# Embedding of a vision-transformer tower: both normalizations from one pass of statistics on PSUM, bias by TensorE, norm weights folded into the attention's weights

**Trace summary.** One profiled execution on the slowest core, in us unless ns is written; L12 is line 12 of the kernel. 1 busy time (PEld: TensorE's weight loads), 2 busy tenths in 40 slices (PEclk: granted clock), 3 DMA queues, 4 the chain that ended last, 5 costly groups with the idle time before them and its releaser, 6 DMA issues. The chain is left out here.

```text
span 2143.6 us, 71723 instructions
## 1 busy us (share of the span) xinstructions
PE 1779.1 (83%) x29315; PEld 1135.4 (53%) x29316; DVE 1334.7 (62%) x2918; ACT 1148.8 (54%) x2338; POOL 1005.0 (47%) x707
## 2 busy tenths in 40 slices
PE   5657777630889999329999999999999999999966
PEld 4435555420778889215555555555555555555544
DVE  7958877760454454575666666666665666656668
ACT  3337767320444444235666666666666666666444
POOL 4510000146000000456777777777777777777521
PEclk9869999855899999659999999999999999999979
DMA  3351000102332221321000000000000000000001
GB/s 118 86 234 68 0 0 0 46 27 93 119 118 87 79 78 50 98 63 33 27 3 27 28 3 27 3 27 28 3 28 3 28 26 5 27 3 3 3 16 46
DMA packets 41111, 94.30 MB, mean 44 GB/s; under 512 B 5980, under 2 KB 23648, under 8 KB 38818
## 3 DMA queue, kind: packets, MB, share of 16 engines
q1 hardware_dynamic: 35700, 77.45, 10.5%
q0 software_dynamic: 4736, 12.85, 1.9%
q10 hardware_dynamic: 432, 0.39, 0.1%
HBM read 58.76 MB, written 31.92 MB: 42 GB/s over the span
## 5 line engine op out<-in xcount | busy, mean ns | idle before, releaser
L1670 PE MATMUL ps_kv<-layer_w_pair,pair 128*128 128x512 f16 x2304 | 545.8, 380 | 0.0
L1600 DVE SCALAR_TENSOR_TENSOR kv<-ps_kv,kv_b 128x512 f32<-128x512 f32 x384 | 265.4, 691 | 380.5 <-PE ps_kv L1670 363.5
L1497 POOL TENSOR_TENSOR kv_pair<-kv,kv_pair 128x1024 f16<-128x1024 f32 x192 | 409.7, 2134 | 136.6 <-ACT kv_pair L1538 136.6
L1670 PEld LDWEIGHTS ps_kv<-layer_w_pair,pair 128*128 128x128 f16 x2304 | 209.4, 98 | 226.7 <-issue 0.6
L1538 ACT ACTIVATE kv_pair<-kv 128x1024 f16<-128x1024 f32 x192 | 200.9, 1047 | 128.6 <-DVE kv L1600 128.6
L1508 POOL TENSOR_TENSOR outer_pair<-outer,outer_pair 128x1024 f16<-128x1024 f32 x96 | 204.8, 2134 | 129.2 <-ACT outer_pair L1568 129.2
L1568 ACT ACTIVATE outer_pair<-outer 128x1024 f16<-128x1024 f32 x96 | 101.5, 1057 | 230.4 <-DVE outer L1619 230.4
L130 PE MATMUL ps_q_or_x<-pair,layer_w_pair 128*128 128x392 f16 x1152 | 213.5, 334 | 7.2 <-PEq L1195 7.2
L130 PE MATMUL ps_q_or_x<-y_pair,layer_w_pair 128*128 128x392 f16 x1152 | 209.7, 332 | 1.2 <-DVE state L1627 1.2
L130 PEld LDWEIGHTS ps_q_or_x<-pair,layer_w_pair 128*128 128x128 f16 x1152 | 111.1, 96 | 102.5 <-DVE layer_w_pair L1374 7.6
L130 PEld LDWEIGHTS ps_q_or_x<-y_pair,layer_w_pair 128*128 128x128 f16 x1152 | 113.4, 99 | 90.8 <-issue 6.5
(11 more groups left out here) (255 smaller groups left out, 3244.7 us busy)
## 6 DMA issues: line engine op xcount, KB each, us to landing
queue<-zeros SPq DMA_DIRECT2D x21, 512.0 KB, 5.9
patches<-in_patches_dram SPq DMA_DIRECT2D x25, 384.0 KB, 3.1
layer_w_raw<-in_qkv_w_dram SPq DMA_DIRECT2D x12, 768.0 KB, 4.2
expert_w_raw<-in_in_w_dram SPq DMA_DIRECT2D x8, 1024.0 KB, 4.9
expert_w_raw<-in_out_w_dram SPq DMA_DIRECT2D x8, 1024.0 KB, 7.4
x_tile<-queue SPq DMA_DIRECT2D x28, 256.0 KB, 2.8
answers<-y_tile SPq DMA_DIRECT2D x27, 256.0 KB, 2.2
answers<-zeros SPq DMA_DIRECT2D x8, 512.0 KB, 6.7
```

The lines of the kernel that those rows point to most:

```text
L1497: pool.tensor_tensor(kv_pair[:, parity, j, LO], kv[:, j], kv_pair[:, parity, j, HI], ALU.subtract).then_inc(kv_split, 1)
L1600: dve.scalar_tensor_tensor(kv[:, j, p % BATCH, :], ps_kv[:, p % 2, :], 1.0 / WS, kv_b[:, s, :], ALU.mult, ALU.add).then_inc(kv_copied, 1)
L1670: mm = pe.matmul(ps_kv[:, p % 2, :], x, w_qkv[:, b, m, D:3 * D], start=(n == 0), stop=(n == len(terms) - 1))
```

**Starting point.**

- time, median of 3 runs: 2145.61 us (2144.24 to 2147.84)
- profiled execution: 2145.3 us, span 2143.6 us
- TensorE busy: 1779.1 us (83% of the span)
- VectorE busy: 1334.7 us (62%)
- ScalarE busy: 1148.8 us (54%)
- GpSimd busy: 1005.0 us (47%)

**Task.**

```python
h = einsum('bnf,df->bnd', patches, W) + b                   # embedding
x0 = (h - mean(h)) / sqrt(var(h) + 1e-5)                    # _layernorm, first normalization
n = (x0 - mean(x0)) / sqrt(var(x0) + 1e-5) * norm_w + norm_b   # attention's own, second
qkv = n @ qkv_w.T + qkv_b
...
h = h + attention(qkv) @ proj_w.T + proj_b + x0
```

**Modification.** The bias becomes a nineteenth matmul in each tile: a matrix of ones against bias rows. The embedded tile stays in PSUM, in one of four banks instead of two. VectorE takes statistics there once, and both inverse deviations follow from the one variance: the first from `var + eps`, the second from `(1 + eps) * var + eps * eps` (in the scaled units of PSUM). ScalarE normalizes with the second, straight from PSUM; VectorE writes `h + x0` to the residual in one pass, which takes GpSimd's addition away. The norm's weight is multiplied into the attention's weights, and its bias is sent through the unscaled weights by six small float32 matmuls and added to the attention's biases. This preparation now lies inside the embedding's block. Patches are held three deep instead of two, the embedding's weights are loaded and split in two halves, and the loops over tiles are written out.

```diff
--- before.py
+++ after.py
@@ -31,6 +31,7 @@
+DEEP, HELD = 3, 4
...
+def attention_constants(nc, ctx, d):
+    def sb(name, shape, dt=F32):
+        return ctx.enter_context(nc.sbuf_tensor(name, shape, dt))
+    def sem(name):
+        return ctx.enter_context(nc.semaphore(name))
+    c = Prepared()
...
+    def sync(sp):
+        sp.dma_start(w_raw[:, :, :], d["qkv0_w"]).then_inc(loaded, 16)
+        sp.dma_start(norm_w[:, :], d["norm_wcol"]).then_inc(loaded, 16)
+        sp.dma_start(norm_b[:, :], d["norm_bcol"]).then_inc(loaded, 16)
+        sp.dma_start(v_raw[:, :], d["qkv0_bcol"]).then_inc(loaded, 16)
+        for row in (0, 32):
+            sp.dma_start(bias_raw[row:row + 1, :], d["qkv0_b"][:, 0:2 * D]).then_inc(loaded, 16)
+    def scalar(act, j):
+        if j == 4:
+            act.wait_ge(loaded, 96)
+            act.activation(norm_ws[:, :], norm_w[:, :], ACT.Copy, scale=WS).then_inc(scaled, 1)
+            act.wait_ge(scaled, 1)
+        if 4 <= j < 4 + DC:
+            k = j - 4
+            act.activation(c.w_pair[:, HI, k, :], w_raw[:, k, :], ACT.Copy, scale=norm_ws[:, k:k + 1]).then_inc(w_hi, 1)
+        if j == 12:
+            act.wait_ge(added, 4)
+            act.activation(c.bias_rows[0:1, :], bias[0:1, :], ACT.Copy, scale=WS)
+            act.activation(bias_hi[32:33, :], bias[32:33, :], ACT.Copy, scale=WS).then_inc(rounded, 1)
+            act.activation(c.v_bs[:, :], v_b[:, :], ACT.Copy, scale=WS)
+    def vector(dve, j):
+        if j == 4:
+            dve.wait_ge(loaded, 96)
+            for k in range(DC):
+                dve.tensor_copy(norm_bs[:, k, :], norm_b[:, k:k + 1].to_broadcast([P, 33])).then_inc(spread, 1)
+            dve.memset(c.bias_rows[:, :], 0.0).then_inc(added, 1)
+        if 6 <= j < 6 + DC:
+            k = j - 6
+            dve.wait_ge(w_hi, k + 1)
+            dve.scalar_tensor_tensor(c.w_pair[:, LO, k, :], w_raw[:, k, :], norm_ws[:, k:k + 1], c.w_pair[:, HI, k, :],
+                                     ALU.mult, ALU.subtract)
+        if j == 10:
+            dve.wait_ge(summed, 1)
+            for row in (0, 32):
+                dve.tensor_tensor(bias[row:row + 1, :], c.ps_b[row:row + 1, :], bias_raw[row:row + 1, :], ALU.add).then_inc(added, 1)
+            dve.tensor_tensor(v_b[:, :], c.ps_v[:, 0:DC], v_raw[:, 4:6], ALU.add).then_inc(added, 1)
+        if j == 14:
+            dve.wait_ge(rounded, 1)
+            dve.scalar_tensor_tensor(c.bias_rows[32:33, :], bias[32:33, :], WS, bias_hi[32:33, :], ALU.mult, ALU.subtract)
+    def tensor(pe, j):
+        if j != 8:
+            return
+        pe.wait_ge(spread, DC)
+        for k in range(DC):
+            pe.matmul(c.ps_b[0:33, :], norm_bs[:, k, :], w_raw[:, k, 0:2 * D], start=(k == 0), stop=(k == DC - 1))
+        for m in range(DC):
+            for k in range(DC):
+                mm = pe.matmul(c.ps_v[:, m:m + 1], w_raw[:, k, 2 * D + m * P:2 * D + (m + 1) * P], norm_bs[:, k, 0:1],
+                               start=(m == 0 and k == 0), stop=(k == DC - 1), skip_group_check=True)
+        mm.then_inc(summed, 1)
+    c.sync, c.scalar, c.vector, c.tensor = sync, scalar, vector, tensor
+    return c
+def embed_and_norm(nc, d, keep, ahead):
...
+        ps_embed = ctx.enter_context(nc.psum_tensor("ps_embed", [P, HELD, 512], F32))
+        ahead.ps_b = ctx.enter_context(nc.psum_tensor("ps_qk_b", [P, 512], F32))
+        ahead.ps_v = ctx.enter_context(nc.psum_tensor("ps_v_b", [P, 512], F32))
...
+        def held(t):
+            return ps_embed[:, t % HELD, 0:D]
+        def mean_var(t):
+            return ps_embed[:, t % HELD, D:D + 2]
+        def unit(t):
+            return ps_embed[:, t % HELD, D + 2:D + 3]
...
+            def load(t):
+                if t >= DEEP:
+                    sp.wait_ge(patches_split, t - DEEP + 1)
+                sp.dma_start(patches[:, t % DEEP, :, :].rearrange("p c t -> p (c t)"),
+                             d["patches"][t]).then_inc(patches_loaded[t % DEEP], 16)
+            sp.dma_start(w_raw[:, 0:HALF, :], d["tok_w"][:, 0:HALF, :]).then_inc(w_loaded[0], 16)
+            load(0)
+            sp.dma_start(w_raw[:, HALF:FC, :], d["tok_w"][:, HALF:FC, :]).then_inc(w_loaded[1], 16)
+            load(1)
+            load(2)
+            ahead.sync(sp)
+            for t in range(3, TILES):
+                load(t)
...
+            def root(t):
                 act.wait_ge(h_known, t + 1)
+                for k in range(2):
+                    out = act.activation(std[:, t % 2, k:k + 1], mean_var(t)[:, 1:2], ACT.Sqrt, bias=eps[:, k:k + 1],
+                                         scale=(1.0, 1.0 + EPS)[k])
+                out.then_inc(std_made, 1)
+            def norm(t):
+                if t >= 2:
+                    act.wait_ge(transposed, t - 1)
+                wait_apart(act, residual_made, t + 1, passed)
+                act.activation(n0[:, t % 2, :], held(t), ACT.Identity, bias=shift[:, t % 2, 1:2],
+                               scale=rstd[:, t % 2, 1:2]).then_inc(n0_made, 1)
+            def out_hi(t):
+                act.wait_ge(transposed, t + 1)
+                act.activation(normed_t[:, HI, :, t * P:(t + 1) * P],
+                               ps_t[:, t % 2, 0:D].rearrange("p (c t) -> p c t", c=DC), ACT.Copy).then_inc(t_hi, 1)
...
+            for j in steps(0, 4):
+                if j + 2 < TILES:
+                    hi(j + 2)
+                if 0 <= j - 1 < TILES:
+                    root(j - 1)
+                if 0 <= j - 2 < TILES:
+                    norm(j - 2)
+                if 0 <= j - 4 < TILES:
+                    out_hi(j - 4)
+                ahead.scalar(act, j)
...
-            def make_h(t, s):
-                dve.wait_ge(embedded, made(t))
-                dve.scalar_tensor_tensor(residual[:, bass.ds(t, 1), :], ps_embed[:, s:s + 1, 0:D], 1.0 / WS, tok_b[:, None, :],
-                                         ALU.mult, ALU.add).then_inc(h_made, 1)
...
-            def x0_stats(t, s):
-                wait_apart(dve, x0_made, t + 1, passed)
-                dve.bn_stats(stats2[:, s, :], x0[:, s, :]).then_inc(x0_summed, 1)
-            def norm2(t, s):
-                dve.wait_ge(rstd2_made, t + 1)
-                if later(t):
-                    dve.wait_ge(n1_made, t - 1)
-                dve.tensor_scalar(n0[:, s, :], x0[:, s, :], mean_var2[:, s, 0:1], rstd2[:, s:s + 1],
-                                  ALU.subtract, ALU.mult).then_inc(n0_made, 1)
-            def times_w(t, s):
-                dve.wait_ge(n0_made, t + 1)
-                dve.tensor_tensor(n0[:, s, :], n0[:, s, :], norm_w[:, :], ALU.mult).then_inc(nw_made, 1)
-            def plus_b(t, s):
-                dve.wait_ge(nw_made, t + 1)
-                dve.wait_ge(transposed, free(t))
-                dve.tensor_tensor(n1[:, s, :], n0[:, s, :], norm_b[:, :], ALU.add).then_inc(n1_made, 1)
...
+            def h_stats(t):
+                dve.wait_ge(embedded, t + 1)
+                dve.bn_stats(stats[:, t % 2, :], held(t)).then_inc(h_summed, 1)
+            def h_mean_var(t):
                 wait_apart(dve, h_summed, t + 1, passed)
+                dve.bn_aggr(mean_var(t), stats[:, t % 2, :]).then_inc(h_known, 1)
+            def invert(t):
+                if t >= 2:
+                    dve.wait_ge(n0_made, t - 1)
                 dve.wait_ge(std_made, t + 1)
+                dve.reciprocal(rstd[:, t % 2, :], std[:, t % 2, :]).then_inc(rstd_made, 1)
+            def shifts(t):
                 dve.wait_ge(rstd_made, t + 1)
+                dve.scalar_tensor_tensor(shift[:, t % 2, :], mean_var(t)[:, 0:1].to_broadcast([P, 2]), -1.0, rstd[:, t % 2, :],
+                                         ALU.mult, ALU.mult).then_inc(shift_made, 1)
+                dve.scalar_tensor_tensor(grow[:, t % 2:t % 2 + 1], unit(t), 1.0, rstd[:, t % 2, 0:1],
+                                         ALU.mult, ALU.add).then_inc(shift_made, 1)
+            def update(t):
+                dve.wait_ge(shift_made, 2 * t + 2)
+                dve.tensor_scalar(residual[:, t, :], held(t), grow[:, t % 2:t % 2 + 1], shift[:, t % 2, 0:1],
+                                  ALU.mult, ALU.add).then_inc(residual_made, 1)
+            def out_lo(t):
                 dve.wait_ge(t_hi, t + 1)
+                dve.tensor_tensor(normed_t[:, LO, :, t * P:(t + 1) * P],
+                                  ps_t[:, t % 2, 0:D].rearrange("p (c t) -> p c t", c=DC),
+                                  normed_t[:, HI, :, t * P:(t + 1) * P], ALU.subtract).then_inc(t_split, 1)
...
+            for j in steps(1, 5):
+                if 0 <= j - 5 < TILES:
+                    out_lo(j - 5)
+                if 0 <= j - 1 < TILES:
+                    h_stats(j - 1)
+                if 0 <= j - 2 < TILES:
+                    invert(j - 2)
+                if 0 <= j - 1 < TILES:
+                    h_mean_var(j - 1)
+                if 0 <= j - 2 < TILES:
+                    shifts(j - 2)
```

(245 more changed lines are left out.)

35 lines of the change are left out of this document (removed).

**Effect.** Run time went down by 2.4%.

The kernel after takes 2094.09 us (median of 4 runs, 2092.06 to 2094.98) against 2144.93 us before (median of 4, one run more than in the table of the kernel before): a ratio of 0.9761 (95% interval 0.9744 to 0.9777), or 51 us less.

The account below looks back on a forecast made before the run. VectorE was taken to bound the embedding; start near 9 us, 70 for 25 tiles, folding 4, drain 5 and entry 1.5 put the attention near 90 instead of 139.69 us, 50 us earlier: 2096 us, range 2085 to 2110.

Parts of the forecast that it names:

- VectorE bounds the stage: In the embedding of the kernel before, VectorE was taken as the bound, busy 19.73 of 20 us, some 4.4 us a tile.
- way to slower: In the embedding, GpSimd's subtract holds up three remaining wide VectorE passes: 5.5 us a tile, 2160 us in all; slower 0.02.
- main line: In each embedding tile, wide VectorE passes are taken out, leaving about 1.9 us on VectorE; a tile takes 2.8 us.
- The loop that would bind: Per embedding tile, VectorE's 1.9 us, then ScalarE's normalization and high half at about 0.42 us each: 2.75 us.
- TensorE's own time: Per embedding tile, 19 matmuls at 2.14/18 us plus two transposes of about 0.2 us: 2.7 us at full clock.
- The sum: Embedding up to the attention's start: start near 9 us, tiles 70, folding 4, drain 5, entry 1.5; attention near 90 us.
- What follows is unchanged: From the attention's start on, nothing changes, so the 50 us of earlier start all lies on the path.
- The clock: In the embedding, a lower granted clock (0.89 in that window), named as a more likely small miss, costs 10 us.

**Why the prediction was right: VectorE's passes no longer stand still behind GpSimd.**

**The main cause.** The kernel became 51 us faster because its first stage ends sooner: the attention's first matmul moved from 139.69 to 87.66 us, 52.0 us. About half of that is a collision that went away. VectorE's second normalization, from SBUF to SBUF, stood still while GpSimd's subtract ran: it averaged 1352 ns, and in the kernel before with the subtract alone cut to a sixth it took 499 ns, a tile 3.45 instead of 4.66 us, the embedding from its first matmul to its last write took 92.2 instead of 117.7 us, the attention started at 113.18 us, 26.5 us earlier, and the time fell to 2118.1 us. The other 25.5 us, from there to the kernel after, are split by the traces: 14.0 us of a shorter embedding (92.2 against 78.2 us; with fewer passes on VectorE a tile takes 2.76 us), 9.2 us of gap between the stages (10.5 against 1.3 us, as the attention's weights are now prepared ahead) and 2.3 us of an earlier first matmul. That the preparation ahead counts is shown: put back into a block of its own, it moved the attention's start 10.9 us later. For the 14.0 us the fewer passes are argued from the traces; no run separates them from the third patch buffer, the four PSUM banks and the loops written out.

The Trainium skill ("SBUF — State Buffer", section "Who interferes with whom") says that VectorE's two-port instructions, `tensor_scalar` among them, and GpSimd's exclude each other from a shared pair of ports for a whole instruction. The trace agrees: the two started together, VectorE's pass took 1.78 us and ended 0.14 us after GpSimd's 1.64 us. Since the pass takes 0.40 us alone, part of it, by these records, went by while the subtract still ran. The same section says that a VectorE instruction with at most one SBUF input, outside those modes, does not contend with GpSimd. The trace agrees here too: VectorE's update of the residual, which reads its tile from PSUM, takes 543 ns with the full subtract and with a sixth of it.

**VectorE bounds the stage.** Right. It was busy 19.73 of 20 us. But part of that busy time was standing still. The prediction spoke of GpSimd's subtract holding up a pass only in its way to slower; its main line counted passes, and had the collision in its sum without saying that this was half of the gain. Its strongest way to slower, the same collision on the passes that read PSUM (the attention at 154 us, a sum that leaves out its 4 us for folding the weights), did not happen: 19 of the 25 updates ran while the subtract did, and none took more than 544 ns.

**The loop that would bind.** Right: 2.75 us were forecast for VectorE's passes followed by two on ScalarE, and a round takes 2.76 us. Exchanging the two ScalarE passes, which takes one of them out of the loop, brought a tile to 2.29 us and the time to 2081.76 us, so the loop did bind. That the two agree to 0.01 us is luck in part. Two terms were too small: the update takes 543 instead of 420 ns and the normalization 563 instead of 420. The high half was too large (375 ns, 420 forecast), and neighbouring passes of one engine overlap in the records (the low half begins at 51.55 and takes 0.42 us, the statistics begin at 51.89), which makes up for the rest.

**TensorE's own time.** Too high: 2.7 us a tile were forecast, 2.29 measured. The 19 matmuls take 2.07 us from one tile to the next (14.05 to 16.12 us) where 2.26 were priced, and the two transposes lengthen that by 0.22 us together, to 2.29 us (16.12 to 18.41), and not by 0.2 us each.

**The sum.** Forecast: attention near 90 us. Measured: 87.66. TensorE started at 8.14 us (9 forecast). From there to the stage's last write it took 78.2 us, where 79 were forecast (70 for the tiles, 4 for folding the attention's weights, 5 for the drain from the last embedding matmul to the last write), but the parts lie otherwise. The embedding's matmuls were over 68.6 us after the first (8.14 to 76.72), where 74 were forecast: while one of the four banks was free, TensorE's tiles began 2.29 us apart (18.41 to 25.29 and 34.79 to 46.26 us). VectorE did not go faster for it: from 18.39 us on its statistics of successive tiles began 2.76 us apart, and up to 3.97 us apart at the steps that fold the weights. So TensorE's lead came back as a longer drain, 9.6 us (76.72 to 86.36) where 5 were forecast. The folded preparation, put back outside, ended the embedding 3.3 us earlier (4 forecast). The next block's entry took 1.3 us (1.5 forecast). The misses cancel to 2.3 us.

**What follows is unchanged.** Nearly: of the 52.0 us, 50.4 are left at the end of the span. Between the attention's end (52.2 us earlier) and the end of the experts (49.4 us earlier) 2.8 us are lost, and 1.0 us comes back behind it. Other changes to the stage shift likewise on the way to the end: exchanging ScalarE's two passes gained 10.7 us at the attention's start and 12.3 us of the time, the preparation put outside cost 10.9 and 8.1 us. No run looked into it, and its cause stays open.

**The clock.** The small miss feared, a lower granted clock, went the other way: 1.00 in every stretch from 0 to 80 us, where it had been 0.74 to 0.94 between 20 and 100 us. Only the first tile ran slower, 3.83 us for its 18 matmuls against 2.13 for the next, after TensorE had stood idle for the first 8.14 us; the granted clock of that stretch (1.00) doesn't show it, and no run looked into it.

**What to carry to other kernels.**

When a group's mean is far above that of its twin (1352 against 508 ns for the same operation and size), look in the timeline at what runs beside the slow ones before counting passes: a VectorE that was 98% busy here was standing still for about a fifth of the stage (25.5 of 117.7 us, by the run with the subtract cut to a sixth). The passes left on VectorE read PSUM and the other normalization went to ScalarE, which took the collision away. After such a change, find the loop over in-order engines that binds next: one exchange of two lines on ScalarE was worth another 12 us here.

**What the runs showed of the hardware that was not expected.**

- The update that reads PSUM takes 543 ns where the same operation from SBUF takes 400 ns when undisturbed. The Trainium skill ("VectorE: DVE Perf Modes", section "Why PSUM operands drop a tier") says that a PSUM source keeps a float32 pass out of the doubled rate. The direction agrees with the trace, 543 against 400 ns; no run here separates that rate from other costs of reading PSUM.
- The weights' low-half passes in the kernel after (two SBUF inputs) average 1680 ns for the attention's weights, and 1071 ns when GpSimd's subtract is cut to a sixth. The one that began 0.11 us behind a subtract took 2.35 us, the other 1.01 us, and a copy of the norm's bias within SBUF took 1.29 us beside a subtract and 0.17 us with the short one: these passes collide as well.
